# The depthwise convolution of a Mamba layer as diagonal matmuls on TensorE instead of multiply-adds on VectorE

## The chip, the cores and the metric

One Trainium2 chip, one core of it. The metric is the device time of one execution in microseconds (us). The time before is the median of three runs; the profile shows one further execution.

## The reference, cut to what matters

Four layers one after another on 8 sequences of 512 tokens and 256 channels, each followed by a layer norm: a Mamba layer, a mixture of experts, a Mamba layer with other weights, a butterfly feed-forward. The change is inside the two Mamba layers:

```python
xz = jnp.einsum('bld,ed->ble', hidden_states, in_proj_w)
x, z = jnp.split(xz, 2, axis=-1)                 # 512 inner channels each
xc = jnp.transpose(x, (0, 2, 1))
conv = jax.lax.conv_general_dilated(xc, kern, ..., padding=[(D_CONV - 1, 0)],
                                    feature_group_count=D_INNER)   # D_CONV = 4, one kernel per channel
u = jax.nn.silu(conv + conv1d_b[None, :, None])
x_dbl = jnp.einsum('bld,rd->blr', ut, x_proj_w)  # dt_low, B, C
delta = jax.nn.softplus(dt_low @ dt_proj_w.T + dt_proj_b)
# scan over 512 tokens, 16 states per channel: h = exp(delta*A)*h + delta*B*u ; y = sum_n h*C
out_z = (y + ut * D_param) * jax.nn.silu(z)
```

So `conv[t] = w[3]*x[t] + w[2]*x[t-1] + w[1]*x[t-2] + w[0]*x[t-3]`, channel by channel.

## The kernel before, in words

The 512 inner channels lie in four chunks of 128 partitions (`C` = 4), tokens along the free dimension (`L` = 512), all in fp32. A batch (sequence) `g` is worked through in 32 steps: step `s` is chunk `s // 8` and two of the 16 states. There are 16 batches, 8 for each of the two Mamba layers.

In a step, ScalarE makes the decays (`decays`, lines 627 and 629, three instructions) in one of two halves of `ring` in PSUM, GpSimd makes the input terms (`dbu`, L460, four buffers), VectorE runs the scan over both states (L1098, in place in `ring`) and multiplies by C (`read_out`, L1108, into one of two halves of `prod`), and TensorE adds the two halves up into `y` by a product with the identity (`state_sum`, L862). `decays(s)` waits until `read_out(s-2)` is done; `read_out(s)` waits until `state_sum(s-2)` is done; `state_sum(s)` waits for `read_out(s)`. At steps 8, 16, 24, and at step 0 of the next batch, VectorE multiplies the finished chunk of `y` by the gate (`gate`, L1115), behind that step's `read_out`. The gate at step 16 waits for `state_sum(15)`, which completes chunk 1. At step 7 VectorE also takes the statistics of the norm of the batch before.

The preparation of batch `g+1` is woven into the steps of batch `g` by hand-written tables. Each engine is a queue in order, and the pieces stand behind the step's own work:

```python
PE_AT = dict(out=(1, 2, 3, 4), T=(5, 7), X=(8, 8, 10, 11), xdbl=16, dt=(18, 18, 19, 19), Z=(23, 24, 25, 26))
ACT_AT = dict(xT=(7, 9), u_init=(10, 11, 13, 14), norm=18, u=17, xdbl=19, delta=21, z=(27, 28, 29, 30), zs=31)
DVE_AT = dict(gate=0, res=(4, 6), stats=7, conv=(10, 11, 13, 14))
POOL_AT = dict(norm=16, delta=27)
```

The pieces: transpose of x (`pre_T`, L802), copied out by ScalarE (`pre_xT`, L577); input projection of a chunk (`pre_X`, L811, two products) into one of the two PSUM banks `pj`; `u_init` on ScalarE (L584: tap 3 and bias, into `u`); `conv` on VectorE (L1088: three multiply-adds per chunk, reading `pj` shifted, adding into `u`); Silu over `u` (`pre_u`, L589); projection to dt_low, B and C (`pre_xdbl`, L818, four products), copied by ScalarE (L595); `pre_dt` (L827, one product per chunk); softplus on ScalarE (`pre_delta`: two instructions per chunk, L604 and L605, then Exp L608 and Ln L610 over all chunks); the last sum of it on GpSimd (`add_tail`, L442); the z projection (`gate_Z`, L836), copied (`take_z`, L615) and put through Silu (`gate_z`, L619).

The first batch of each layer has nothing to hide behind: its preparation runs as a chain before step 0. In layer 1 (that is, the second Mamba layer) VectorE and GpSimd are then still at work on the gathers, sums and norms of the experts' rows (L1290, L1130, L1141; L513, L431); GpSimd comes to `add_tail` only when the norm of all eight batches is behind it.

Of the kernel before, what the change touches and what calls it, by code (L numbers as in the profile page):

```python
# [5 lines left out]
ALU = mybir.AluOpType  # L6
# [10 lines left out]
def build(nc, hbm, out):  # L17
# [23 lines left out]
    with ctx:  # L41
# [3 lines left out]
        def sem(name):  # L45
            return ctx.enter_context(nc.semaphore(name))
# [37 lines left out]
        with ExitStack() as own:  # L84
            def sb1(name, shape, dt=FP32):
                return own.enter_context(nc.sbuf_tensor(name, shape, dt))
            yz = sb1("yz", [P, 2, C, L])
            xT = sb1("xT", [P, K, L])
            u = sb1("u", [P, 2, C, L])
            delta = sb1("delta", [P, 2, C, L])  # L90
            du = sb1("du", [P, C, L])
            xd_row = sb1("xd_row", [2 * N + RMAX, L])
            rows_bc = sb1("rows_bc", [P, N, 2, L])
            dbu = sb1("dbu", [P, DBU, 2, L])
# [83 lines left out]
        a_exp, a_ready, skip_made = sem("a_exp"), sem("a_ready"), sem("skip_made")  # L178
        xT_ps, xT_sb = sem("xT_ps"), sem("xT_sb")
        xin_ps, xin_sb = sem("xin_ps"), sem("xin_sb")  # L180
        conv_tap, u_ready = sem("conv_tap"), sem("u_ready")
        xdbl_ps, xdbl_sb, bc_stored = sem("xdbl_ps"), sem("xdbl_sb"), sem("bc_stored")
        bc_loaded = [sem(f"bc_loaded{j}") for j in range(PAIRS)]
        dt_ps, dt_sb, sp_exp, ln_ready = sem("dt_ps"), sem("dt_sb"), sem("sp_exp"), sem("ln_ready")
# [40 lines left out]
        def half(t, g):  # L225

            return t[:, g % 2, :, :]
# [12 lines left out]

        PE_AT = dict(out=(1, 2, 3, 4), T=(5, 7), X=(8, 8, 10, 11), xdbl=16, dt=(18, 18, 19, 19), Z=(23, 24, 25, 26))
        ACT_AT = dict(xT=(7, 9), u_init=(10, 11, 13, 14), norm=18, u=17, xdbl=19, delta=21, z=(27, 28, 29, 30), zs=31)
        DVE_AT = dict(gate=0, res=(4, 6), stats=7, conv=(10, 11, 13, 14))
        POOL_AT = dict(norm=16, delta=27)

        block = ctx.enter_context(nc.Block())

# [161 lines left out]
        def _(pool):  # L411
# [49 lines left out]
                                        in1=rows_bc[:, 2 * j:2 * j + 2, 0, :], op=ALU.mult).then_inc(dbu_made, 1)  # L461

            def mamba(lay):
                add_tail(lay * B)
                for b in range(B):
                    g = b + lay * B
                    for s in range(STEPS):
                        if b and s == POOL_AT["norm"]:
                            norm_power(g - 1 + lay * B, True)
                        if b < B - 1 and s == POOL_AT["delta"]:  # L470
                            add_tail(g + 1)
                        if s % PAIRS == 0:
                            chunk_du(g, s // PAIRS)
                        input_terms(g, s)
                norm_power(2 * lay * B + B - 1)
# [97 lines left out]
        def _(act):  # L573
# [2 lines left out]
                ge(act, z_ps, C * g)  # L576
                nc.scalar.activation(xT[:, k, :], pj[:, k, :], ACT.Copy).then_inc(xT_sb, 1)  # L577

            def u_init(g, c):

                act.wait_ge(xin_ps, C * g + c + 1)
                ge(act, du_ready, C * (g - 1))
                ge(act, y_summed, STEPS * (g - 1))
                nc.scalar.activation(half(u, g)[:, c, :], pj[:, c % 2, :], ACT.Identity,  # L584
                                     scale=conv_w[:, c, PAD:PAD + 1], bias=chan[:, 0, c:c + 1]).then_inc(xin_sb, 1)

            def pre_u(g):
                act.wait_ge(conv_tap, C * PAD * (g + 1))
                nc.scalar.activation(half(u, g), half(u, g), ACT.Silu).then_inc(u_ready, 1)  # L589

            def pre_xdbl(g, R):
# [49 lines left out]
            def mamba(lay):  # L641
                R = RANKS[lay]
                g = lay * B
                act.wait_ge(w_loaded, 16 * W_DMAS * (lay + 1))
                ge(act, a_ready, lay)
                nc.scalar.activation(a_neg[:, :, :], a_log[:, :, :], ACT.Exp).then_inc(a_exp, 1)
                act.wait_ge(ident_made, 1)
                for c in range(C):
                    nc.scalar.activation(skip[:, c, :], ident[:, :], ACT.Copy,
                                         scale=chan[:, 2, c:c + 1]).then_inc(skip_made, 1)  # L650
                if lay:
                    act.wait_ge(dense_stored, 32)
                for k in range(K):
                    pre_xT(g, k)
                for c in range(C):
                    u_init(g, c)
                pre_u(g)
                pre_xdbl(g, R)
                pre_delta(g)
                act.wait_ge(a_ready, lay + 1)  # L660

                for b in range(B):
                    g = b + lay * B
                    for s in range(STEPS):
                        decays(g, s)
                        if b == 0:
                            if 4 <= s < 4 + C:
                                take_z(g, s - 4)
                            if s == 4 + C:
                                gate_z(g)  # L670
                        if b < B - 1:
                            for k in range(K):
                                if s == ACT_AT["xT"][k]:
                                    pre_xT(g + 1, k)
                            for c in range(C):
                                if s == ACT_AT["u_init"][c]:
                                    u_init(g + 1, c)
                            if s == ACT_AT["u"]:
                                pre_u(g + 1)
                            if s == ACT_AT["xdbl"]:  # L680
                                pre_xdbl(g + 1, R)
                            if s == ACT_AT["delta"]:
                                pre_delta(g + 1)
                            for c in range(C):
                                if s == ACT_AT["z"][c]:
                                    take_z(g + 1, c)
                            if s == ACT_AT["zs"]:
                                gate_z(g + 1)
                        if b and s == ACT_AT["norm"]:
                            normalise(b - 1, g - 1 + lay * B)  # L690
# [98 lines left out]
        def _(pe):  # L789
# [16 lines left out]
            def pre_X(g, c):  # L806
                pe.wait_ge(xT_sb, K * (g + 1))
                if c >= 2:
                    pe.wait_ge(conv_tap, PAD * (C * g + c - 1))
                for k in range(K):  # L810
                    i = nc.tensor.matmul(pj[:, c % 2, :], w_in[:, k, c * P:(c + 1) * P], xT[:, k, :],  # L811
                                         start=(k == 0), stop=(k == K - 1))
                i.then_inc(xin_ps, 1)

            def pre_xdbl(g, R):
                pe.wait_ge(u_ready, g + 1)
# [49 lines left out]
            def mamba(lay):  # L866
# [2 lines left out]
                pe.wait_ge(w_loaded, 16 * W_DMAS * (lay + 1))  # L869
                for k in range(K):  # L870
                    pre_T(g, k)
                for c in range(C):
                    pre_X(g, c)
                pre_xdbl(g, R)
                for c in range(C):
                    pre_dt(g, R, c)

                for b in range(B):
                    g = b + lay * B
                    for s in range(STEPS):  # L880
# [7 lines left out]
                        if b < B - 1:  # L888
                            for k in range(K):
                                if s == PE_AT["T"][k]:  # L890
                                    pre_T(g + 1, k)
                            for c in range(C):
                                if s == PE_AT["X"][c]:
                                    pre_X(g + 1, c)
                            if s == PE_AT["xdbl"]:
                                pre_xdbl(g + 1, R)
                            for c in range(C):
                                if s == PE_AT["dt"][c]:
                                    pre_dt(g + 1, R, c)
                            for c in range(C):  # L900
                                if s == PE_AT["Z"][c]:
                                    gate_Z(g + 1, c)
# [176 lines left out]

        @block.vector  # L1080
        def _(dve):
            def conv(g, c):

                dve.wait_ge(xin_sb, C * g + c + 1)
                for k in range(1, PAD + 1):
                    if k > 1:
                        dve.wait_ge(conv_tap, PAD * (C * g + c) + k - 1)
                    nc.vector.scalar_tensor_tensor(  # L1088
                        out=half(u, g)[:, c, k:L], in0=pj[:, c % 2, 0:L - k],
                        scalar=conv_w[:, c, PAD - k:PAD - k + 1], in1=half(u, g)[:, c, k:L],  # L1090
                        op0=ALU.mult, op1=ALU.add).then_inc(conv_tap, 1)

            def scan(g, s):

                dve.wait_ge(dA_ready, STEPS * g + s + 1)
# [48 lines left out]
            def mamba(lay):  # L1144
# [3 lines left out]
                nc.vector.tensor_scalar(a_neg[:, :, :], a_neg[:, :, :], -1.0, None, ALU.mult).then_inc(a_ready, 1)  # L1148
                if lay:
                    norm_experts(0, 1)  # L1150
                for c in range(C):
                    conv(g, c)
                if lay:
                    norm_experts(1, B // 2 - 1)
                    norm_expert(B - 1, 0, 0)
# [1 line left out]
                for b in range(B):  # L1157
                    g = b + lay * B
                    for s in range(STEPS):
                        scan(g, s)  # L1160
                        read_out(g, s)
                        if s % PAIRS == DVE_AT["gate"]:
                            if s:
                                gate(g, s // PAIRS - 1)
                            elif b:
                                gate(g - 1, C - 1)
                        if b < B - 1:
                            for c in range(C):
                                if s == DVE_AT["conv"][c]:
                                    conv(g + 1, c)  # L1170
# [239 lines left out]
```

## Time and profile before

| what | value |
|---|---|
| median of 3 runs | 2953.61 us (2948.73 to 2958.37) |
| the profiled execution: its time, its span | 2953.89 us, 2952.1 us |
| TensorE (matmul) busy | 2220.4 us, 75% |
| VectorE busy | 2151.1 us, 73% |
| GpSimd busy | 1604.0 us, 54% |
| ScalarE busy | 1328.8 us, 45% |
| mean granted TensorE clock | 0.91 of full speed |

The span is the time from the first to the last instruction of the profiled execution. Busy shares are means over stages that differ: two Mamba layers (about 50 to 1115 us and 1640 to 2705 us), the experts between them, the feed-forward behind. Matmul records overlap one another, so TensorE's busy time is larger than the time in which it could have done the same work back to back.

### The profile page before, as it was taken

What the parts mean: (1) busy time and instruction counts of PE and PEld (TensorE: products, weight loads), DVE (VectorE), ACT (ScalarE), POOL (GpSimd) and SP (SyncE); (2) the same over time, 40 slices, a digit from 0 to 9 for tenths busy, and PEclk for the clock granted to TensorE, in tenths of its full rate; (3) what the DMA queues carried; (4) which work ended last, traced back from release to release, by engine and by line L of the source; (5) the groups of instructions that cost most, each with busy time, mean ns of one, the idle gap of its engine ahead of it and who ended that gap; (6) DMA issues with size and microseconds to landing.
All of it is one profiled execution on the core that took longest, in us unless ns stands there. A gap on an engine that the chain in (4) does not pass through costs nothing.

```text
span 2952.1 us, 21200 instructions
## 1 busy us (share of the span) xinstructions
PE 2220.4 (75%) x6232; PEld 1148.7 (39%) x6232; DVE 2151.1 (73%) x1791; ACT 1328.8 (45%) x2392; POOL 1604.0 (54%) x893
## 2 busy tenths in 40 slices
PE   4876777777777756499995577777776777767998
PEld 1332323232332326388882223233332323223665
DVE  3988989898988993100025889898988989896222
ACT  4555454646455441122233454646555454643221
POOL 3665766666665761783004766666665766663000
PEclk7998999999998996699997789889999999899999
DMA  7020302203030304586643211303030312201000
GB/s 277 1 114 1 114 30 86 87 29 115 1 114 1 114 0 140 205 303 219 197 155 105 102 65 51 114 1 115 1 114 2 114 39 76 97 19 54 36 36 22
DMA packets 99455, 255.72 MB, mean 87 GB/s; under 512 B 17041, under 2 KB 68625, under 8 KB 80674
## 3 DMA queue, kind: packets, MB, share of 16 engines
q1 hardware_dynamic: 93122, 227.37, 21.7%
q0 software_dynamic: 6240, 27.27, 2.5%
q8 instruction: 40, 0.66, 0.1%
q14 instruction: 53, 0.43, 0.0%
HBM read 222.63 MB, written 23.59 MB: 83 GB/s over the span
## 4 chain that ended last, share of the span: by engine, by line
PE 39%; DVE 36%; issue 13%; ACT 8%; POOL 2%; DMA 1%; DVEq 0%; PEld 0%; SPq 0%; POOLq 0%; PEldq 0%; ACTq 0%
DVE ring L1098 25%; PE y L862 11%; PE pj L981 5%; DVE prod L1108 5%; PE pj L1060 4%; DVE u L1088 3%; PE ring L968 3%; PE y L968 3%; PE y L860 2%; ACT ring L629 2%; PE ring L1047 2%; PE y L1047 2%; PE pj L836 2%; PE pj L818 2%; PE pj L827 1%
## 5 line engine op out<-in xcount | busy, mean ns | idle before, releaser
L460 POOL TENSOR_TENSOR dbu<-du,rows_bc 128x1024 f32<-128x1024 f32 x512 | 1205.0, 2358 | 704.0 <-DVE ring L1098 698.9
L862 PE MATMUL y<-prod,ident 128*128 128x512 f32 x2048 | 1077.6, 656 | 463.1 <-DVE prod L1108 461.9
L1098 DVE TENSOR_TENSOR_SCAN ring<-ring,dbu 128x1024 f32<-128x1024 f32 x512 | 1171.4, 2288 | 152.0 <-ACT ring L629 116.5
L862 PEld LDWEIGHTS y<-prod,ident 128*128 128x128 f32 x2048 | 387.7, 203 | 1082.4 <-DVE prod L1108 706.1
L629 ACT ACTIVATE ring<-delta,a_neg 128x512 f32<-128x512 f32 (+1 forms) x1024 | 657.7, 673 | 0.6
L1108 DVE TENSOR_TENSOR prod<-ring,rows_bc 128x1024 f32<-128x1024 f32 x512 | 626.6, 1224 | 20.5 <-PE y L862 3.0
L627 ACT ACTIVATE ring<-zero_col 128x1 f32<-128x1 f32 x512 | 87.1, 170 | 881.2 <-DVE prod L1108 864.4
L1263 DVE TENSOR_TENSOR yt<-pj,b 128x512 f32<-128x512 f32 x23 | 15.9, 692 | 330.6 <-PE pj L981 330.6
L860 PE MATMUL y<-u,skip 128*128 128x512 f32 x128 | 81.3, 721 | 132.7 <-DVE prod L1108 132.7
L981 PE MATMUL pj<-w,hid 128*128 128x256 f32 x736 | 162.7, 379 | 0.0
L430 POOL TENSOR_SCALAR ve<-mv 128x4 f32<-128x4 f32 x32 | 7.4, 231 | 277.4 <-DVE mv L1134 276.3
L1088 DVE SCALAR_TENSOR_TENSOR u<-pj,conv_w,u 128x511 f32<-128x511 f32 (+2 forms) x192 | 143.0, 746 | 15.4 <-ACT u L584 10.9
L513 POOL DMA_INDIRECT prod<-y_sorted,dest x32 | 32.3, 1009 | 219.7 <-DMA y_sorted<-yt 210.9
L981 PEld LDWEIGHTS pj<-w,hid 128*128 128x128 f32 x736 | 138.1, 190 | 17.9
L811 PE MATMUL pj<-xT,w_in 128*128 128x512 f32 x256 | 128.2, 636 | 15.9 <-DVE u L1088 14.0
L1341 DVE TENSOR_TENSOR x<-x,pj 128x512 f32 x16 | 11.0, 688 | 160.3 <-PE pj L1060 160.3
L846 PE MATMUL pj<-w_out,yz 128*128 128x256 f32 x512 | 120.2, 379 | 1.6 <-DVE yz L1115 1.6
L836 PE MATMUL pj<-xT,w_in 128*128 128x512 f32 x256 | 120.5, 593 | 0.0
L717 ACT ACTIVATE hid<-ring,b 128x256 f32<-128x256 f32 x92 | 38.6, 471 | 168.9 <-PE ring L968 168.9
L846 PEld LDWEIGHTS pj<-w_out,yz 128*128 128x128 f32 x512 | 97.1, 190 | 40.2 <-issue 26.8
L1060 PE MATMUL pj<-f_down,f_hid 128*128 128x256 f32 x512 | 111.8, 379 | 0.0
L442 POOL TENSOR_TENSOR delta<-delta,yz 128x512 f32<-128x512 f32 x64 | 79.2, 1272 | 49.7 <-ACT yz L610 49.7
(147 smaller groups left out, 2167.3 us busy)
## 6 DMA issues: line engine op xcount, KB each, us to landing
rows_bc<-xdbl_scratch SPq DMA_DIRECT2D x128, 1024.0 KB, 4.7
w<-in_W SPq DMA_DIRECT2D x46, 1024.0 KB, 5.7
bf_w<-in_up_w POOLq DMA_DIRECT2D x7, 1024.0 KB, 6.5
bf_w<-in_down_w POOLq DMA_DIRECT2D x7, 1024.0 KB, 7.0
x_sorted<-zero_row SPq DMA_DIRECT2D x1, 5888.0 KB, 28.7
xg<-x_sorted SPq DMA_DIRECT2D x23, 256.0 KB, 5.8
y_sorted<-yt SPq DMA_DIRECT2D x23, 256.0 KB, 5.9
g_rows<-x SPq DMA_DIRECT2D x8, 512.0 KB, 3.0
```

Of the source, the lines that this page charges most:

```text
L460: nc.gpsimd.tensor_tensor(out=dbu[:, s % DBU, :, :], in0=du[:, c:c + 1, :].broadcast_to([P, 2, L]), in1=rows_bc[:, 2 * j:2 * j + 2, 0, :], ...
L629: a = nc.scalar.activation(ring[:, s % 2, i, i:L], half(delta, g)[:, c, i:L], ACT.Exp, scale=a_neg[:, c, 2 * j + i:2 * j + i + 1])
L836: i = nc.tensor.matmul(pj[:, c % 2, :], w_in[:, k, DI + c * P:DI + (c + 1) * P], xT[:, k, :], start=(k == 0), stop=(k == K - 1))
L846: m = nc.tensor.matmul(pj[:, i // 2, (i % 2) * D:(i % 2 + 1) * D], half(yz, g)[:, c, i * P:(i + 1) * P], w_out[:, c, :], start=(c == 0), s ...
L860: nc.tensor.matmul(y[:, c % 2, :], skip[:, c, :], half(u, g)[:, c, :], start=True, stop=False)
L862: m = nc.tensor.matmul(y[:, c % 2, :], ident[:, :], prod[:, s % 2, i, :], start=False, stop=(j == PAIRS - 1 and i == 1))
L968: m = nc.tensor.matmul(banks[2 + f // 2][:, (f % 2) * TS:(f % 2 + 1) * TS], w1[:, s, k, f * P:(f + 1) * P], xgT[:, k, :], start=(k == 0), ...
L981: m = nc.tensor.matmul(banks[6 + s][:, r * D:(r + 1) * D], hid[:, f, r * P:(r + 1) * P], w2[:, s, f, :], start=(f == 0), stop=(f == FB - 1))
L1060: m = nc.tensor.matmul(banks[6 + i // 2][:, (i % 2) * D:(i % 2 + 1) * D], f_hid[:, f, i * P:(i + 1) * P], f_down[:, f, :], start=(f == 0), ...
L1088: nc.vector.scalar_tensor_tensor(out=half(u, g)[:, c, k:L], in0=pj[:, c % 2, 0:L - k], scalar=conv_w[:, c, PAD - k:PAD - k + 1], in1=half( ...
L1098: nc.vector.tensor_tensor_scan(out=h, data0=h, data1=flat(dbu[:, s % DBU, :, :]), initial=0.0, op0=ALU.mult, op1=ALU.add).then_inc(scan_do ...
L1108: nc.vector.tensor_tensor(out=prod[:, s % 2, :, :], in0=ring[:, s % 2, :, :], in1=rows_bc[:, 2 * j:2 * j + 2, 1, :], op=ALU.mult).then_inc ...
```

## The change

In `mamba`, GpSimd builds once per layer, ahead of `add_tail`, 16 diagonal matrices `taps` (identity times tap weight, 4 chunks by 4 taps, 128x128 each) in one instruction of 128x2048 elements. For each chunk ScalarE now copies the input projection out of PSUM into `xs` (`take_x`), TensorE multiplies the four diagonal matrices by `xs` shifted by 0 to 3 columns and adds up in the same PSUM bank (`conv`), and ScalarE moves the result with the bias into `u` (`take_conv`). VectorE's `conv` and ScalarE's `u_init` are gone. The tables are set anew.

```diff
-        PE_AT = dict(out=(1, 2, 3, 4), T=(5, 7), X=(8, 8, 10, 11), xdbl=16, dt=(18, 18, 19, 19), Z=(23, 24, 25, 26))
-        ACT_AT = dict(xT=(7, 9), u_init=(10, 11, 13, 14), norm=18, u=17, xdbl=19, delta=21, z=(27, 28, 29, 30), zs=31)
-        DVE_AT = dict(gate=0, res=(4, 6), stats=7, conv=(10, 11, 13, 14))
-        POOL_AT = dict(norm=16, delta=27)
+        PE_AT = dict(out=(1, 2, 3, 4), T=(5, 6), X=(8, 8, 12, 12), conv=(10, 10, 14, 14), xdbl=18,
+                     dt=(20, 20, 21, 21), Z=(24, 25, 26, 27))
+        ACT_AT = dict(xT=(7, 8), x=(10, 10, 14, 14), conv=(12, 13, 16, 17), norm=19, u=18, xdbl=20, delta=22,
+                      z=(28, 29, 30, 31), zs=31)
+        DVE_AT = dict(gate=0, res=(4, 6), stats=7)
+        POOL_AT = dict(norm=16, delta=28)
...
             def mamba(lay):        # GpSimd
+                pool.wait_ge(ident_made, 1)
+                pool.wait_ge(w_loaded, 16 * W_DMAS * (lay + 1))
+                if lay:
+                    pool.wait_ge(dense_stored, 32)
+                shape = [P, C * DCONV, P]
+                nc.gpsimd.tensor_tensor(out=taps..., in0=ident...broadcast_to(shape),
+                                        in1=conv_w...broadcast_to(shape), op=ALU.mult).then_inc(taps_made, 1)
                 add_tail(lay * B)
...
-            def u_init(g, c):
+            def take_x(g, c):
                 act.wait_ge(xin_ps, C * g + c + 1)
+                ge(act, conv_ps, C * g + c - 1)
+                nc.scalar.activation(xs[:, c % 2, :], pj[:, c % 2, :], ACT.Copy).then_inc(xin_sb, 1)
+
+            def take_conv(g, c):
+                act.wait_ge(conv_ps, C * g + c + 1)
                 ge(act, du_ready, C * (g - 1))
                 ge(act, y_summed, STEPS * (g - 1))
                 nc.scalar.activation(half(u, g)[:, c, :], pj[:, c % 2, :], ACT.Identity,
-                                     scale=conv_w[:, c, PAD:PAD + 1], bias=chan[:, 0, c:c + 1]).then_inc(xin_sb, 1)
+                                     bias=chan[:, 0, c:c + 1]).then_inc(conv_sb, 1)
...
             def pre_X(g, c):
                 pe.wait_ge(xT_sb, K * (g + 1))
                 if c >= 2:
-                    pe.wait_ge(conv_tap, PAD * (C * g + c - 1))
+                    pe.wait_ge(conv_sb, C * g + c - 1)
...
+            def conv(g, c):
+                pe.wait_ge(taps_made, g // B + 1)
+                pe.wait_ge(xin_sb, C * g + c + 1)
+                for k in range(DCONV):
+                    i = nc.tensor.matmul(pj[:, c % 2, k:L], taps[:, c, PAD - k, :], xs[:, c % 2, 0:L - k],
+                                         start=(k == 0), stop=(k == PAD))
+                i.then_inc(conv_ps, 1)
...
-            def conv(g, c):        # VectorE
-                dve.wait_ge(xin_sb, C * g + c + 1)
-                for k in range(1, PAD + 1):
-                    if k > 1:
-                        dve.wait_ge(conv_tap, PAD * (C * g + c) + k - 1)
-                    nc.vector.scalar_tensor_tensor(
-                        out=half(u, g)[:, c, k:L], in0=pj[:, c % 2, 0:L - k],
-                        scalar=conv_w[:, c, PAD - k:PAD - k + 1], in1=half(u, g)[:, c, k:L],
-                        op0=ALU.mult, op1=ALU.add).then_inc(conv_tap, 1)
```

Ahead of step 0 of a layer, TensorE's order becomes X of chunks 0 and 1, `conv` of 0 and 1, X of 2 and 3, `conv` of 2 and 3, and ScalarE's `take_x` and `take_conv` follow it in the same pairs.

## Rows read from the trace of the kernel before

**Rows 1.** The page's chain of work that ended last, shares by engine.

```profile
PE 39%; DVE 36%; issue 13%; ACT 8%; POOL 2%; DMA 1%; DVEq 0%; PEld 0%; SPq 0%; POOLq 0%; PEldq 0%; ACTq 0%
```

**Rows 2.** Windows view, one batch: stretch, length, PE, PEld, DVE, ACT, POOL busy, clock, DMA.

```profile
535.25:668.25 133.00, 97.89 (x225) 40.05 (x226) 123.79 (x91) 72.64 (x130) 86.77 (x45) 0.94 0.17 64
```

**Rows 3.** Groups of instructions, whole kernel: count, busy us, mean ns, idle before.

```profile
L1088 DVE SCALAR_TENSOR_TENSOR u<-pj,conv_w,u 128x511 f32<-128x511 f32 (+2 forms) x192 | 143.0, 746 | 15.4 <-ACT u L584 10.9
...
L460 POOL TENSOR_TENSOR dbu<-du,rows_bc 128x1024 f32<-128x1024 f32 x512 | 1205.0, 2358 | 704.0 <-DVE ring L1098 698.9
...
L615 ACT ACTIVATE yz<-pj 128x512 f32<-128x512 f32 x64 | 36.8, 576 | 4.0 <-PE pj L836 4.0
...
L589 ACT ACT_TABLE_LOAD x16 | 20.5, 1283 | 0.3
```

**Rows 4.** Timeline of VectorE, batch of layer 0: start, duration, instruction, idle before.

```profile
593.38 2.30 DVE L1098 TENSOR_TENSOR_SCAN ring<-ring,dbu 128x1024 f32<-128x1024 f32 x1 [0.42 <-ACT ring L629]
...
626.92 1.23 DVE L1108 TENSOR_TENSOR prod<-ring,rows_bc 128x1024 f32<-128x1024 f32 x1
...
665.27 0.68 DVE L1115 TENSOR_TENSOR yz<-y,yz 128x512 f32<-128x512 f32 x1
...
676.26 2.29 DVE L1098 TENSOR_TENSOR_SCAN ring<-ring,dbu 128x1024 f32<-128x1024 f32 x1
...
679.72 2.29 DVE L1098 TENSOR_TENSOR_SCAN ring<-ring,dbu 128x1024 f32<-128x1024 f32 x1
...
690.64 2.30 DVE L1098 TENSOR_TENSOR_SCAN ring<-ring,dbu 128x1024 f32<-128x1024 f32 x1 [7.37 <-ACT ring L629]
```

**Rows 5.** Timeline of TensorE, the same batch (each fp32 product is two records).

```profile
632.20 3.97 PE L811 MATMUL pj<-xT,w_in 128*128 128x512 f32 x8
636.01 3.60 PE L862 MATMUL y<-prod,ident 128*128 128x512 f32 x8
639.45 1.88 PE L811 MATMUL pj<-xT,w_in 128*128 128x512 f32 x4
...
668.18 3.63 PE L818 MATMUL pj<-u,w_x 128*48 128x512 f32 x8
...
679.20 2.14 PE L827 MATMUL pj<-xd_row,w_dt 16*128 16x512 f32 x4
```

**Rows 6.** Timeline of ScalarE, the same batch.

```profile
677.71 0.67 ACT L604 ACTIVATE yz<-pj,chan 128x512 f32<-128x512 f32 x1
...
680.36 0.69 ACT L604 ACTIVATE yz<-pj,chan 128x512 f32<-128x512 f32 x1 [0.25 <-PE pj L827]
...
682.81 1.91 ACT L608 ACTIVATE yz<-yz 128x2048 f32<-128x2048 f32 x1
```

**Rows 7.** Timeline, all engines, start of layer 0.

```profile
13.71 6.09 PE L811 MATMUL pj<-xT,w_in 128*128 128x512 f32 x8 [0.69 <-ACT xT L577]
...
28.27 1.91 ACT L589 ACTIVATE u<-u 128x2048 f32<-128x2048 f32 x1 [1.08 <-DVE u L1088]
```

**Rows 8.** Timeline, all engines, start of layer 1.

```profile
1585.53 1.67 DVE L1290 SCALAR_TENSOR_TENSOR x<-prod,w_top,x 128x256 f32<-128x256 f32 x4 [2.29 <-DMA prod<-y_sorted,dest]
...
1592.38 1.67 DVE L1290 SCALAR_TENSOR_TENSOR x<-prod,w_top,x 128x256 f32<-128x256 f32 x4 [2.15 <-DMA prod<-y_sorted,dest]
...
1595.27 4.53 DVE L1088 SCALAR_TENSOR_TENSOR u<-pj,conv_w,u 128x511 f32<-128x511 f32 x6
...
1606.89 1.91 ACT L589 ACTIVATE u<-u 128x2048 f32<-128x2048 f32 x1 [1.10 <-DVE u L1088]
...
1626.09 1.91 ACT L610 ACTIVATE yz<-yz 128x2048 f32<-128x2048 f32 x1
...
1635.37 1.67 DVE L1290 SCALAR_TENSOR_TENSOR x<-prod,w_top,x 128x256 f32 x4 [2.54 <-DMA prod<-y_sorted,dest]
...
1641.47 5.07 POOL L442 TENSOR_TENSOR delta<-delta,yz 128x512 f32<-128x512 f32 x4
...
1650.34 2.30 DVE L1098 TENSOR_TENSOR_SCAN ring<-ring,dbu 128x1024 f32<-128x1024 f32 x1 [3.65 <-POOL dbu L460]
```

More of the change, by code:

```diff
@@ L89, in build @@
             u = sb1("u", [P, 2, C, L])
+            taps = sb1("taps", [P, C, DCONV, P])
+            xs = sb1("xs", [P, 2, L])
             delta = sb1("delta", [P, 2, C, L])
@@ L180, in build @@
         xin_ps, xin_sb = sem("xin_ps"), sem("xin_sb")
-        conv_tap, u_ready = sem("conv_tap"), sem("u_ready")
+        taps_made, conv_ps, conv_sb, u_ready = sem("taps_made"), sem("conv_ps"), sem("conv_sb"), sem("u_ready")
         xdbl_ps, xdbl_sb, bc_stored = sem("xdbl_ps"), sem("xdbl_sb"), sem("bc_stored")
@@ L463, in mamba @@
             def mamba(lay):
+                pool.wait_ge(ident_made, 1)
[3 more added lines that the diff above has]
+                shape = [P, C * DCONV, P]
+                nc.gpsimd.tensor_tensor(
+                    out=taps[:, :, :, :].rearrange("p c k o -> p (c k) o"),
+                    in0=ident[:, :].rearrange("p (a o) -> p a o", a=1).broadcast_to(shape),
+                    in1=conv_w[:, :, :].rearrange("p c k -> p (c k)").rearrange("p (m a) -> p m a", a=1).broadcast_to(shape),
+                    op=ALU.mult).then_inc(taps_made, 1)
                 add_tail(lay * B)
@@ L584, in u_init @@
                 nc.scalar.activation(half(u, g)[:, c, :], pj[:, c % 2, :], ACT.Identity,
-                                     scale=conv_w[:, c, PAD:PAD + 1], bias=chan[:, 0, c:c + 1]).then_inc(xin_sb, 1)
+                                     bias=chan[:, 0, c:c + 1]).then_inc(conv_sb, 1)
             def pre_u(g):
-                act.wait_ge(conv_tap, C * PAD * (g + 1))
+                act.wait_ge(conv_sb, C * (g + 1))
                 nc.scalar.activation(half(u, g), half(u, g), ACT.Silu).then_inc(u_ready, 1)
@@ L654, in mamba @@
                     pre_xT(g, k)
-                for c in range(C):
-                    u_init(g, c)
+                for c in range(0, C, 2):
+                    take_x(g, c)
+                    take_x(g, c + 1)
+                    take_conv(g, c)
+                    take_conv(g, c + 1)
                 pre_u(g)
@@ L675, in mamba @@
                             for c in range(C):
-                                if s == ACT_AT["u_init"][c]:
-                                    u_init(g + 1, c)
+                                if s == ACT_AT["x"][c]:
+                                    take_x(g + 1, c)
+                            for c in range(C):
+                                if s == ACT_AT["conv"][c]:
+                                    take_conv(g + 1, c)
                             if s == ACT_AT["u"]:
@@ L871, in mamba @@
                     pre_T(g, k)
-                for c in range(C):
+                for c in range(0, C, 2):
                     pre_X(g, c)
+                    pre_X(g, c + 1)
+                    conv(g, c)
+                    conv(g, c + 1)
                 pre_xdbl(g, R)
@@ L894, in mamba @@
                                     pre_X(g + 1, c)
+                            for c in range(C):
+                                if s == PE_AT["conv"][c]:
+                                    conv(g + 1, c)
                             if s == PE_AT["xdbl"]:
@@ L1150, in mamba @@
                     norm_experts(0, 1)
-                for c in range(C):
-                    conv(g, c)
                 if lay:
@@ L1166, in mamba @@
                                 gate(g - 1, C - 1)
[L1167 to L1170, printed above, removed]
                         if b:
```

## The prediction

> **What bounds the kernel now.** I read the chain that ended last first: it is shared by TensorE and VectorE [rows 1], so neither engine's total alone will tell what an edit is worth. I therefore cut the two Mamba layers into batches with the windows view. One batch lasts 133.0 us, of which VectorE is busy for 123.8, matmuls for 97.9, ScalarE for 72.6 [rows 2]. VectorE sets the pace, one step each 3.46 us (676.26 to 679.72 [rows 4]), and most of what it waits for is one stall of 7.37 us each batch, behind the softplus of the next batch on ScalarE, plus 0.42 us at step 0 [rows 4]. Last I read the timelines of the three engines over the steps in which the convolution stands, since each is a queue in order.
>
> **What is removed.** 192 multiply-adds on VectorE, 143.0 us, that is 2.23 us a chunk and 8.9 us a batch [rows 3]. In 14 batches (7 next-batches in each layer) they stand in VectorE's own path: at face value 14 x 8.9 = 125 us. The other two sets are in the preparations ahead of a layer. ScalarE's u_init goes too, replaced by take_conv.
>
> **What TensorE gets.** Four products of 512 columns a chunk. An fp32 product is two records. Eight records took 3.44 us (636.01 to 639.45 [rows 5]), so a record costs 0.43 us, a product 0.86, the convolution of a chunk 3.44 and that of a batch 13.8 us. The products are 512 to 509 columns wide, write PSUM shifted by up to three elements and load a new weight each; the input projection does that last thing at the same 0.43 (L811 in rows 5), the shift no row shows. I bound a record from 0.43 to the 0.76 of the slow burst at the start of the layer (8 in 6.09 us [rows 7]), and take 0.43, as the engine is busy without a gap here.
>
> **Steps 8 to 16, the decisive stretch.** In absolute times of the batch in rows 4 and 5: VectorE's read_out(8) starts at 626.92. TensorE sums step 8 and comes to X of chunks 0 and 1 at 632.20, done at 636.01; nothing ahead of that is changed but one transpose, a step earlier. From there its queue up to state_sum(15) now holds: state_sum 9 to 15, seven times 1.72 = 12.0; X of chunks 2 and 3, 3.4; four convolutions, 13.8. Together 29.2 us, so it ends at 665.25 if TensorE never waits. It doesn't: the copies and takes of ScalarE come in time (copy of chunk 0 at 635.0, wanted at 639.4; take_conv(1) done by 647.2, X of chunk 3 wanted at about 651.5; copies of chunks 2 and 3 by 653.9, wanted at 656.7 and 660.1), and the prod halves are full ahead of it. VectorE's gate at step 16 needs state_sum(15), so it can't start before about 665.4. Before it started at 665.27 [rows 4]. The 8.9 us that VectorE no longer works, it waits, in pieces: at step 11 for decays that stand behind both take_x, at step 13 for state_sum(11), at step 15 for decays again, and at the gate. TensorE has become the bound of this stretch. Saving here: 0, with +0.2 us.
>
> **The steps behind it, each moved later.** Silu at ScalarE's step 18 just fits. Step by step at 3.46 us, scan(19) comes at 673.0 (before 672.8). The copy of x_dbl at ScalarE's step 20 waits for the four products of TensorE's step 18, which take 3.56 us as before [rows 5] and end at about 678.4; decays(21) are ready at 680.4 where VectorE wants them at 680.0: +0.4. Then dt. Before, TensorE had the products of chunks 0 and 1 ready at its step 18, three steps ahead of ScalarE's step 21, and ScalarE waited 0.25 us for them in all (680.36 [rows 6]); it took 5.1 us from 677.71 to the Exp at 682.81. Now they are at 20, 20, 21, 21 against ScalarE's 22, one step less of lead. With read_out(20) ending at 680.0: state_sum(20) to 681.8, dt(0) to 682.7, while ScalarE is ready at 681.7, a wait of 1.15 us; dt(2) stands behind state_sum(21), which needs read_out(21) at 684.0, so it ends at 686.6 while ScalarE is ready at 685.15, a wait of 1.65. That is 2.8 where 0.25 was, so the stall of 7.37 becomes 9.9: +2.5. At step 31 the copy of z of chunk 3 (0.58 us [rows 3]) now shares the step with the Silu, and the 0.42 us ahead of step 0 becomes 1.0: +0.5. The sum for a batch is 0.2 + 0.4 + 2.5 + 0.5 = +3.6 us; 14 of them +50 us.
>
> **The start of layer 0.** Before, Silu began at 28.27. X of chunks 0 and 1 ends at 13.71 + 6.09 = 19.8 [rows 7]. The taps are there: 2048 elements at twice 2.36 us of L460 [rows 3] are 4.7 us, begun while TensorE transposes. Behind 19.8 come conv 0 and 1, X 2 and 3, conv 2 and 3: 40 records x 0.43 = 17.2, to 37.0. Then take_conv (0.67), 0.2 of signal and a table load of 1.28 [rows 3] that VectorE's taps used to hide: Silu at 39.15, +10.9 us, all on the path.
>
> **The start of layer 1.** Here the wait moves to GpSimd. The taps stand in its queue behind the norms of all eight expert batches, and no convolution can start before them; in the kernel before, VectorE did its first one at 1595.27 [rows 8]. What is queued behind: Silu, x_dbl, dt, softplus. Without the multiply-adds, VectorE's expert sums keep the pace of 6.85 us a batch (1585.53 to 1592.38) and the eighth comes at about 1619.8 instead of 1635.37; GpSimd, which reached add_tail at 1641.47, is free at 1625.9, and the taps are made at 1630.6. The 40 records take 17.2 us and 2.6 more for eight at the slow pace (6.09 less 3.44): 1650.4. With 0.2, 0.67 and 1.28 again, Silu starts at 1652.6, against 1606.89: 45.7 later. Ln ended at 1628.0 (1626.09 + 1.91), now 1673.7, and add_tail starts there instead of at 1641.47: +32.3 us for step 0, which was at 1650.34.
>
> **The sum.** 50 + 11 + 32 = 93. On the profiled execution's 2953.9 us that makes 3047. The median of the runs is 0.3 us below it, so it stays 3047.
>
> **A rule that speaks for the change.** By the Trainium skill (Perfetto Trace Analysis, Identifying the Most-Contended Engine) the engine with the highest occupancy is the one to relieve first; within a batch that is VectorE with 123.8 of 133.0 us [rows 2], and the row bears the rule out as far as it goes. By it the 8.9 us a batch would come back, which is the first rival below.
>
> **The rivals.**
> *The saving arrives (faster).* If TensorE did a record of these products in about half the 0.43 us, or ran well ahead, the gate would not wait. Then a batch gives back 8.9 less the 3.4 of the later tables, 5.5 x 14 = 77 us; with +43 of the two starts the time is 2920; and 2872 if the tables cost nothing either. It decides as soon as the queue of 29.2 us shrinks by more than about 6. For it: VectorE is the busiest engine. Against: that queue is filled with records whose price the rows show. Chance 0.08.
> *Only the starts cost.* ScalarE's waits for dt are absorbed and a batch stays at 133: 2954 + 43 = 2997. For it: the lateness of dt comes out of a schedule of tenths of us. Against: the order of the queues is fixed. 0.13.
> *Slow clock.* In a stretch with gaps the clock is granted in part at its lower level, and a record costs up to 0.76. All 32 records of a batch at that would be 32 x 0.33 x 14 = +148, 3195; a third to a half of it 3100 to 3120. For it: the burst of rows 7. Against: the new queue has fewer gaps than the old. 0.11.
> *The starts cost little and batches gain slightly,* about 2954: 0.04.
> The forecast itself, 3015 to 3080 with the bounds of its terms: 0.64.
>
> **Range and chances.** The range has to reach down to the second rival and up to a part of the third: 2985 to 3100 leaves about 0.2 out. 0.3% of this time is 9 us, about what a measurement can tell. Faster 0.08, same 0.03, slower 0.89.
>
> **What would show it.** VectorE's busy time down by 143 us while the span grows; at the gate of step 16 an idle time ended by state_sum (L862 before), several us, where there was none; TensorE busy without a gap from X of chunk 0 to state_sum(15), at 0.43 us a record; a batch of 136 to 137 us; the stall behind the softplus at about 9.9 us and one step later; waits of ScalarE for dt in every batch; step 0 of layer 0 at about 71 (before 60.0) and GpSimd's taps in layer 1 at 1625 to 1631, with nothing of L1088's kind until then. I am wrong if batches come out under 133 us, which would mean that TensorE's queue is not what holds the gate, or if the records are slower than 0.43, which adds 1.6 us a batch for each 0.05 in the convolution's alone.

## The result, and the profile after

| | us |
|---|---|
| before | 2952.53 median of 4 (2948.73 to 2958.37) |
| after | 3044.06 median of 4 (3038.88 to 3047.45) |
| ratio | 1.0307, 95% interval 1.0284 to 1.0329: slower |
| predicted | 3047, range 2985 to 3100 |

VectorE works 130 us less and the kernel is 91.5 us slower. The page of the changed kernel, first its busy times, then the chain that ended last (answers to [rows 1]):

```profile
PE 2397.8 (79%) x6744; PEld 1254.2 (41%) x6744; DVE 2021.4 (66%) x1599; ACT 1356.6 (45%) x2456; POOL 1608.5 (53%) x895
...
PE 52%; DVE 24%; issue 13%; ACT 7%; POOL 3%; DMA 1%; DVEq 0%; SPq 0%; PEld 0%; POOLq 0%; ACTq 0%; PEldq 0%
```

Before, TensorE and VectorE had 39% and 36% of that chain; now it is 52% and 24%. The work has been taken off one engine of a shared path and put on the other. The windows view of one batch, from gate of step 8 to gate of step 8, in the columns of rows 2:

```profile
376.03:513.42 137.39, 111.01 (x256) 48.21 (x256) 115.65 (x80) 74.44 (x133) 86.68 (x45) 0.92 0.16 62
```

Against [rows 2]: VectorE 8.1 us less, matmuls 13.1 more, and the batch 4.4 us longer. Where VectorE stood idle in that batch, from its timeline (start, duration, instruction, idle before it in brackets):

```profile
376.03 0.68 DVE L1144 TENSOR_TENSOR yz<-y,yz 128x512 f32<-128x512 f32 x1
...
386.08 2.30 DVE L1127 TENSOR_TENSOR_SCAN ring<-ring,dbu 128x1024 f32<-128x1024 f32 x1 [2.45 <-ACT ring L649]
...
396.24 1.22 DVE L1137 TENSOR_TENSOR prod<-ring,rows_bc 128x1024 f32<-128x1024 f32 x1 [0.91 <-PE y L896]
...
403.23 2.30 DVE L1127 TENSOR_TENSOR_SCAN ring<-ring,dbu 128x1024 f32<-128x1024 f32 x1 [2.30 <-ACT ring L649]
...
413.32 0.69 DVE L1144 TENSOR_TENSOR yz<-y,yz 128x512 f32<-128x512 f32 x1 [3.07 <-PE y L896]
...
428.48 2.30 DVE L1127 TENSOR_TENSOR_SCAN ring<-ring,dbu 128x1024 f32<-128x1024 f32 x1 [0.62 <-ACT ring L649]
...
445.44 2.30 DVE L1127 TENSOR_TENSOR_SCAN ring<-ring,dbu 128x1024 f32<-128x1024 f32 x1 [9.94 <-ACT ring L649]
...
452.87 0.69 DVE L1144 TENSOR_TENSOR yz<-y,yz 128x512 f32<-128x512 f32 x1 [0.41 <-PE y L896]
...
478.73 2.30 DVE L1127 TENSOR_TENSOR_SCAN ring<-ring,dbu 128x1024 f32<-128x1024 f32 x1 [0.94 <-ACT ring L649]
```

The first four waits, 2.45 + 0.91 + 2.30 + 3.07 = 8.7 us, lie between the gates of steps 8 and 16 and are, to 0.2 us, the 8.9 us of multiply-adds that are gone; that stretch lasts 37.3 us, as before (665.27 less 628.06, the two gates there, is 37.2). The other four belong to the later tables: before, there were 7.37 and 0.42 [rows 4]. The two products of dt for which ScalarE waits in its softplus, before for 0.25 us in all [rows 6], now cost it 1.57 and 1.41 us:

```profile
431.34 0.69 ACT L624 ACTIVATE yz<-pj,chan 128x512 f32<-128x512 f32 x1 [1.57 <-PE pj L861]
...
435.17 0.69 ACT L624 ACTIVATE yz<-pj,chan 128x512 f32<-128x512 f32 x1 [1.41 <-PE pj L861]
```

TensorE's timeline over the first stretch:

```profile
380.54 3.60 PE L837 MATMUL pj<-xT,w_in 128*128 128x512 f32 x8
383.98 3.60 PE L896 MATMUL y<-prod,ident 128*128 128x512 f32 x8
387.41 7.01 PE L845 MATMUL pj<-xs,taps 128*128 128x512 f32 x16
394.25 3.60 PE L896 MATMUL y<-prod,ident 128*128 128x512 f32 x8
397.69 3.60 PE L837 MATMUL pj<-xT,w_in 128*128 128x512 f32 x8
401.12 3.60 PE L896 MATMUL y<-prod,ident 128*128 128x512 f32 x8
404.56 7.01 PE L845 MATMUL pj<-xs,taps 128*128 128x512 f32 x16
411.40 1.88 PE L896 MATMUL y<-prod,ident 128*128 128x512 f32 x4
413.12 1.02 PE L894 MATMUL y<-u,skip 128*128 128x512 f32 x2
```

No row has an idle time in brackets. From the end of X of chunks 0 and 1 (383.98) to the end of state_sum(15) (413.12) it is 29.14 us, and VectorE's gate starts 0.2 later, at 413.32.

The starts of the two layers. Of layer 0, VectorE's scan of step 0; of layer 1, the taps, the first convolution, Silu, add_tail and the scan of step 0 (answers to [rows 7] and [rows 8]):

```profile
70.21 2.30 DVE L1127 TENSOR_TENSOR_SCAN ring<-ring,dbu 128x1024 f32<-128x1024 f32 x1 [55.65 <-POOL dbu L464]
...
1656.21 3.61 POOL L473 TENSOR_TENSOR taps<-ident,conv_w 128x2048 f32<-128x2048 f32 x1
...
1659.87 8.91 PE L845 MATMUL pj<-xs,taps 128*128 128x512 f32 x16 [39.09 <-POOL taps L473]
...
1681.09 1.91 ACT L609 ACTIVATE u<-u 128x2048 f32<-128x2048 f32 x1
...
1703.27 4.92 POOL L446 TENSOR_TENSOR delta<-delta,yz 128x512 f32<-128x512 f32 x4 [43.46 <-ACT yz L630]
...
1711.94 2.30 DVE L1127 TENSOR_TENSOR_SCAN ring<-ring,dbu 128x1024 f32<-128x1024 f32 x1 [51.01 <-POOL dbu L464]
```

Step 0 of layer 0 is 10.2 us later than before (60.01). Step 0 of layer 1 is 61.6 us later than in [rows 8]; 33.5 of these were there already at the last gate of layer 0 (1113.75 before, 1147.25 now), so the start of layer 1 adds 28.1. TensorE waits 39 us there for the taps. Put together, from the gates of step 8: +10.2 at the first start, +23.3 in seven batches of layer 0, +28.1, +28.5 in seven of layer 1, 90.1 in all, of 90.1 in the span.

### The profile page after: what moved, and what is told of

The parts are those of the page before. It is cut to its first block, busy times and chain, and to the rows that moved or that the text cites. A ratio compares the mean times of both kernels' runs of the same rounds, so it can differ in the third digit from the quotient of the medians.

```text
span 3042.2 us, 22226 instructions
## 1 busy us (share of the span) xinstructions
PE 2397.8 (79%) x6744; PEld 1254.2 (41%) x6744; DVE 2021.4 (66%) x1599; ACT 1356.6 (45%) x2456; POOL 1608.5 (53%) x895
## 4 chain that ended last, share of the span: by engine, by line
PE 52%; DVE 24%; issue 13%; ACT 7%; POOL 3%; DMA 1%; DVEq 0%; SPq 0%; PEld 0%; POOLq 0%; ACTq 0%; PEldq 0%
DVE ring L1127 18%; PE y L896 15%; PE pj L845 6%; PE pj L1021 5%; PE pj L1100 4%; DVE prod L1137 3%; PE pj L837 3%; PE ring L1008 3%; PE y L1008 3%; PE pj L870 2%; ACT ring L649 2%; PE ring L1087 2%; PE y L1087 2%; PE y L894 2%; PE pj L852 2%
## 5 line engine op out<-in xcount | busy, mean ns | idle before, releaser
L1127 DVE TENSOR_TENSOR_SCAN ring<-ring,dbu 128x1024 f32<-128x1024 f32 x512 | 1171.6, 2288 | 338.9 <-ACT ring L649 232.3
L896 PE MATMUL y<-prod,ident 128*128 128x512 f32 x2048 | 1039.1, 637 | 362.0 <-DVE prod L1137 361.6
L1137 DVE TENSOR_TENSOR prod<-ring,rows_bc 128x1024 f32<-128x1024 f32 x512 | 626.8, 1224 | 30.0 <-PE y L896 12.8
L845 PE MATMUL pj<-xs,taps 128*128 128x512 f32 (+3 forms) x512 | 226.2, 595 | 39.1 <-POOL taps L473 39.1
L894 PE MATMUL y<-u,skip 128*128 128x512 f32 x128 | 94.1, 826 | 126.5 <-DVE prod L1137 126.5
L845 PEld LDWEIGHTS pj<-xs,taps 128*128 128x128 f32 x512 | 97.9, 191 | 162.5 <-issue 122.6
L604 ACT ACTIVATE u<-pj,chan 128x512 f32<-128x512 f32 x64 | 44.0, 687 | 207.8 <-PE pj L845 207.8
L837 PE MATMUL pj<-xT,w_in 128*128 128x512 f32 x256 | 120.8, 616 | 1.4 <-ACT xT L591 1.4
L870 PE MATMUL pj<-xT,w_in 128*128 128x512 f32 x256 | 120.9, 595 | 0.0
```

The lines of the kernel that those rows point to most:

```text
L845: i = nc.tensor.matmul(pj[:, c % 2, k:L], taps[:, c, PAD - k, :], xs[:, c % 2, 0:L - k], start=(k == 0), stop=(k == PAD))
L870: i = nc.tensor.matmul(pj[:, c % 2, :], w_in[:, k, DI + c * P:DI + (c + 1) * P], xT[:, k, :], start=(k == 0), stop=(k == K - 1))
L894: nc.tensor.matmul(y[:, c % 2, :], skip[:, c, :], half(u, g)[:, c, :], start=True, stop=False)
L896: m = nc.tensor.matmul(y[:, c % 2, :], ident[:, :], prod[:, s % 2, i, :], start=False, stop=(j == PAIRS - 1 and i == 1))
L1127: nc.vector.tensor_tensor_scan(out=h, data0=h, data1=flat(dbu[:, s % DBU, :, :]), initial=0.0, op0=ALU.mult, op1=ALU.add).then_inc(scan_do ...
L1137: nc.vector.tensor_tensor(out=prod[:, s % 2, :, :], in0=ring[:, s % 2, :, :], in1=rows_bc[:, 2 * j:2 * j + 2, 1, :], op=ALU.mult).then_inc ...
```

## The experiments

Two theories stand against each other for the batch. Theory A, that of the prediction: the volume in TensorE's queue between steps 8 and 16 takes back what VectorE saves, and the later tables cost more on top. The rival: the hand-overs through ScalarE (take_x, take_conv) hold the path, and the tables are harmless. For the start of layer 1: the taps behind the norms, or the chain behind them.

**Only the later tables, on the kernel before.**

```diff
-PE_AT:  xdbl=16, dt=(18, 18, 19, 19), Z=(23, 24, 25, 26)
+PE_AT:  xdbl=18, dt=(20, 20, 21, 21), Z=(24, 25, 26, 27)
-ACT_AT: norm=18, u=17, xdbl=19, delta=21, z=(27, 28, 29, 30)      POOL_AT: delta=27
+ACT_AT: norm=19, u=18, xdbl=20, delta=22, z=(28, 29, 30, 31)      POOL_AT: delta=28
```

> The kernel before, with the convolution left on VectorE and only the later steps of the new tables (u 18, norm 19, x_dbl 18/20, dt 20, 20, 21, 21, delta 22, Z and z one step later). Theory A (the later tables cost by themselves, above all dt, which now comes behind the step that ScalarE needs it at): the stall behind the softplus goes from 7.4 to about 9.9 us, the one at step 0 from 0.4 to 1.0, +3.4 us a batch in 14 batches, about 3000 us. Rival (the tables are harmless, all of the loss is in the matmuls): 2953 us, stall 7.4.

Measured: 3007.9 us, ratio 1.0173 (1.0156 to 1.0190): the later tables alone cost 53 to 55 us. VectorE's timeline in one batch:

```profile
419.03 2.30 DVE L1098 TENSOR_TENSOR_SCAN ring<-ring,dbu 128x1024 f32<-128x1024 f32 x1 [0.62 <-ACT ring L629]
435.99 2.30 DVE L1098 TENSOR_TENSOR_SCAN ring<-ring,dbu 128x1024 f32<-128x1024 f32 x1 [9.94 <-ACT ring L629]
443.42 0.69 DVE L1115 TENSOR_TENSOR yz<-y,yz 128x512 f32<-128x512 f32 x1 [0.41 <-PE y L862]
469.28 2.30 DVE L1098 TENSOR_TENSOR_SCAN ring<-ring,dbu 128x1024 f32<-128x1024 f32 x1 [0.93 <-ACT ring L629]
```

These are, to 0.01 us, the last four waits of the changed kernel's batch, with no convolution on TensorE at all. All of it lies in the 14 batches, 55 us in sum, where the changed kernel's 14 batches cost 52: there the products themselves neither gained nor lost time. The expectation was 8 us short. It lacked the 0.41 at the gate of step 24, which nine of the 14 batches have (4 us); the rest is that the stall is not 9.94 everywhere. In one batch of layer 1 it is 11.95, behind four dt records of 3.78 us instead of 1.98.

**One product of four.** The kernel leaves out the products of taps 0 to 2, everything else stays.

```diff
-                for k in range(DCONV):
+                for k in range(1):
                     i = nc.tensor.matmul(pj[:, c % 2, k:L], taps[:, c, PAD - k, :], xs[:, c % 2, 0:L - k],
-                                         start=(k == 0), stop=(k == PAD))
+                                         start=(k == 0), stop=(k == 0))
```

> The changed kernel with one of the four products of each chunk's convolution, taps 0 to 2 left out of the computation; every hand-over, copy and table stays. Theory A (volume of TensorE's queue between step 8 and step 16 is what ate VectorE's saving): 10.3 us less in that queue, the wait at the gate of step 16 and at step 13 are gone, a short wait at step 11 stays; -5.5 us a batch, -77 in 14, and 24 records fewer ahead of each layer, -10.3 each: about 2946 us. Rival (the hand-overs through ScalarE, take_x and take_conv, hold the path, whatever TensorE does): only the two starts get shorter, about 3023 us.

Measured: 2947.2 us (nine runs, 2936.7 to 2949.2), ratio 0.9965 (0.9950 to 0.9981), where theory A expected 2946 and the rival 3023. The waits of VectorE, total over the kernel with their count and the longest, first of the changed kernel, then of this one (the gate is `yz<-y,yz`):

```profile
DVE yz L1144 <- PE y L896: 52.5, 30, 3.1
```

```profile
DVE yz L1144 <- PE y L896: 9.9, 16, 2.1
```

The wait at the gate of step 16, 3.07 us in each of the 14 batches, is gone (the 9.9 us that are left stand at other gates), hand-overs being the same. Part of the path does go by hand-overs, as the rival says: the batches are 131 to 134 us long, not the 128.5 that 137.4 less 8.9 would be. The wait at step 11, which theory A expected to be short, is the largest of the stretch:

```profile
366.07 2.30 DVE L1127 TENSOR_TENSOR_SCAN ring<-ring,dbu 128x1024 f32<-128x1024 f32 x1 [3.75 <-ACT ring L649]
```

The decays of step 11 stand behind both take_x in ScalarE's queue, and these wait for X of chunks 0 and 1 on TensorE.

**The taps of layer 1 early.** The diagonal matrices of layer 1 are built behind the gather of the third expert batch, and no longer in `mamba` (that part of the diff is left out here).

```diff
             for e in range(B):
                 norm_power(B + e)
                 if e + 2 < B:
                     pool.wait_ge(gathered_added, e + 1)
                     gather(e + 2)
+                    if e == 0:
+                        make_taps(1)      # the same waits and the same instruction as in mamba(1)
```

> The changed kernel with the taps of layer 1 built by GpSimd behind the gather of the third expert batch instead of behind all eight norms. Theory A (the start of layer 1 waits for the taps): the convolution starts at about 1621 instead of 1660, add_tail at about 1662 instead of 1703, -41 us: about 3003 us. Rival (the start is held by the chain x_dbl, dt, softplus and the reload of clocks and tables anyway, or the gathers get late by the 3.6 us of the taps): less than -15 us, above 3029.

Measured: 3002.2 us, ratio 1.0160 (1.0143 to 1.0177), 42 us less than the changed kernel. The timeline of layer 1's start:

```profile
1615.43 3.62 POOL L473 TENSOR_TENSOR taps<-ident,conv_w 128x2048 f32<-128x2048 f32 x1
...
1621.35 7.01 PE L851 MATMUL pj<-xs,taps 128*128 128x512 f32 x16
...
1664.67 5.07 POOL L446 TENSOR_TENSOR delta<-delta,yz 128x512 f32<-128x512 f32 x4
```

The convolution comes 38.5 us earlier, add_tail 38.6. The queue place of the taps was the whole of that start's loss and more.

**dt one step earlier.**

```diff
-                     dt=(20, 20, 21, 21), Z=(24, 25, 26, 27))
+                     dt=(19, 19, 20, 20), Z=(24, 25, 26, 27))
```

> The changed kernel with dt at TensorE's steps 19, 19, 20, 20 instead of 20, 20, 21, 21; nothing else. Theory A (2.5 us of each batch's loss is ScalarE waiting for dt): ScalarE's waits for dt vanish, the stall goes from 9.9 back to about 7.4, -2.5 us in 14 batches, -35: about 3009 us. Rival (the stall is longer because the slow clock follows a longer gap, or because TensorE's backlog only moves elsewhere): within 10 us of 3044.

Measured: 3008.6 us, ratio 1.0177 (1.0160 to 1.0194), 35 less than the changed kernel. The stall behind the softplus:

```profile
439.87 2.30 DVE L1127 TENSOR_TENSOR_SCAN ring<-ring,dbu 128x1024 f32<-128x1024 f32 x1 [8.14 <-ACT ring L649]
```

From 9.94 to 8.14, not to 7.4: of ScalarE's two waits for dt one is left, 1.27 us, so 0.7 of the expected 2.5 us is missing. That the total came out as expected is luck. The batches are 133.9 to 135.6 us long against 137.2 to 139.8, on average 2.7 less: 1.9 between the gates of steps 16 and 24, and 0.7 between those of steps 8 and 16, where the edit changes nothing. There, in four of the 14 batches, TensorE sums step 8 at a granted clock of 1.00 (four records in 1.88 us) instead of about 0.57 (3.16 us in the batch shown above), its queue starts and ends that much earlier, and the stretch lasts 35.6 us instead of 37.3. Against that the start of layer 1 is 3.4 us longer, for which there is no cause shown.

**Both repairs.** The two edits above together.

> The changed kernel with both repairs, taps of layer 1 early and dt one step earlier. Theory A (the two losses are independent): 3044 - 42 - 35 = 2967 us, still not below the kernel before, since the queue of TensorE between steps 8 and 16 still takes back all that VectorE saves. Rival (the two overlap, or what was left was only these two): 2953 or less.

Measured: 2967.3 us, ratio 1.0045 (1.0028 to 1.0061). They add up to within 1 us, closer than the runs of one kernel agree with each other, and the kernel is still 0.3% to 0.6% slower than before: the convolution on TensorE has so far bought nothing.

**The same products spread out.** With the early taps, the tables only:

```diff
-        PE_AT = dict(out=(1, 2, 3, 4), T=(5, 6), X=(8, 8, 12, 12), conv=(10, 10, 14, 14), xdbl=18,
-                     dt=(20, 20, 21, 21), Z=(24, 25, 26, 27))
-        ACT_AT = dict(xT=(7, 8), x=(10, 10, 14, 14), conv=(12, 13, 16, 17), norm=19, u=18, xdbl=20, delta=22,
-                      z=(28, 29, 30, 31), zs=31)
+        PE_AT = dict(out=(1, 2, 3, 4), T=(5, 6), X=(7, 7, 12, 13), conv=(9, 10, 15, 16), xdbl=19,
+                     dt=(21, 21, 22, 22), Z=(25, 26, 27, 27))
+        ACT_AT = dict(xT=(7, 8), x=(10, 11, 15, 16), conv=(13, 14, 18, 20), norm=17, u=20, xdbl=22, delta=24,
+                      z=(28, 29, 30, 30), zs=31)
...
-        POOL_AT = dict(norm=16, delta=28)
+        POOL_AT = dict(norm=16, delta=29)
```

> The changed kernel with the early taps and tables that spread the same products: X at 7, 7, 12, 13, convolutions at 9, 10, 15, 16 (the last one and, by the order within a step, the one of step 15 behind state_sum(15)), the pieces behind them one or two steps later with the lead of dt kept. Nothing is removed. Theory A (the gate of step 16 waited for a queue; out of that stretch the products are hidden): the waits at the gate and at steps 11, 13 and 15 go, a batch takes about 126 us instead of 137, 14 of them -110 against the kernel before, +10 and -13 at the two starts: about 2841 us. Rival (TensorE or the hand-overs through ScalarE hold the batch wherever the products stand): 2960 us or more.

Measured: 2847.2 us, ratio 0.9639 (0.9623 to 0.9656). A stretch of the length of one batch, in the columns of rows 2:

```profile
460.00:586.30 126.30, 111.45 (x264) 49.41 (x264) 115.49 (x79) 74.88 (x133) 87.02 (x45) 0.95 0.17 67
```

The same work of both engines as in the changed kernel's batch, in 11.1 us less. Of these, 9.0 lie between the gates of steps 8 and 16 and 2.1 behind them, where the tables differ too. From gate to gate of steps 8 and 16 it is 28.3 us instead of 37.3, in all but the first batch of each layer, and that is also what the last batch of a layer takes, which prepares nothing: in this stretch the preparation is hidden entirely. VectorE's waits at the gates fall from 52.5 to:

```profile
DVE yz L1150 <- PE y L902: 7.6, 5, 2.1
```

**The softplus in four pieces, too.**

```diff
-ACT_AT: delta=24,                  z=(28, 29, 30, 30)
+ACT_AT: delta=(24, 25, 26, 27),    z=(29, 29, 30, 30)   # chunks 0 and 1; chunks 2 and 3; Exp; Ln
```

> The same with the softplus of the next batch cut into four pieces at ScalarE's steps 24 to 27 (two chunks, two chunks, Exp, Ln). Theory A, continued: the stall of 7.4 us becomes one of about 2.4 at the Ln with its two table loads; about 121 us a batch, about 2775 us. Rival (the later Ln makes add_tail on GpSimd, and with it z, late): 2830 or more.

Measured: 2763.2 us, ratio 0.9356 (0.9341 to 0.9372), the fastest version; most batches take 119.7 us.

**The softplus in four pieces, on the kernel before.** `delta=(21, 22, 23, 24)` there, nothing else.

> The kernel before, convolution on VectorE, with only the softplus cut into four pieces at ScalarE's steps 21 to 24. If the stall behind it is the largest wait of VectorE there, it falls from 7.4 to about 2.4 us: 14 x 5 = 70, about 2884 us. Rival (VectorE only waits elsewhere): about 2950. It also says what the convolution on TensorE is worth by itself: the run before this one minus this one.

Measured: 2839.8 us, ratio 0.9615 (0.9599 to 0.9631): 113 us, not 70. The stall is gone altogether, and a batch takes 126.0 us on average where it took 134.0. ScalarE's timeline at the Ln:

```profile
525.79 1.28 ACT L634 ACTIVATE ring<-delta,a_neg 128x512 f32<-128x512 f32 x2
527.09 1.28 ACT L615 ACT_TABLE_LOAD   x1
528.38 1.91 ACT L615 ACTIVATE yz<-yz 128x2048 f32<-128x2048 f32 x1
530.20 0.16 ACT L632 ACTIVATE ring<-zero_col 128x1 f32<-128x1 f32 x1
530.36 1.28 ACT L634 ACT_TABLE_LOAD   x1
```

and VectorE's waits for decays in the whole kernel, which were 116.5 us:

```profile
DVE ring L1104 <- ACT ring L634: 7.4, 16, 1.4
```

I had expected a block of ScalarE to fit only into the idle time of one step, about 2.1 us. By the rows it may be about twice that, an estimate: ScalarE begins decays(s) when read_out(s-2) ends, and decays(s+1) are wanted when read_out(s) ends, two steps of 3.46 us later. Two sets of decays take 2.8 of these 6.9 us, so a block of 4.1 us between them fits, and 0.6 more where a gate falls in. The Ln with its two table loads, 4.55 us from 527.09, stands at step 24, which has a gate, and just fits. Two other rows bear the estimate out. In the run before this one the Ln stands at step 27 without a gate, and VectorE waits 0.41 us behind it (4.55 less 4.1 is 0.45). In the kernel before, the whole softplus blocked ScalarE for 11.6 us, from 677.71 to the end of the decays' table load at 689.29; less 4.1 that is 7.5, and the stall was 7.37.

What the convolution on TensorE is worth by itself, once it is placed well, is the difference of the last two: 2839.8 - 2763.2 = 77 us, of the 125 that VectorE's busy time promised. That compares kernels of different tables, and the faster one also has the early taps. Most of the other 48 us lies in the batches: 126.0 us on average against 120.0, so 6.0 of the 8.9 us come back. A batch of the faster kernel holds about 3.0 us of waits of VectorE, 1.8 for decays in three places and 1.2 for dbu, where that of the other one holds 0.4 to 0.8. The largest two:

```profile
505.32 2.30 DVE L1139 TENSOR_TENSOR_SCAN ring<-ring,dbu 128x1024 f32<-128x1024 f32 x1 [0.97 <-ACT ring L660]
...
535.59 2.30 DVE L1139 TENSOR_TENSOR_SCAN ring<-ring,dbu 128x1024 f32<-128x1024 f32 x1 [1.19 <-POOL dbu L464]
```

The second is what the rival of the split on the spread tables warned of, add_tail late on GpSimd, in a small measure. The two starts together take 3 us more.

## Why the prediction was right, and where it was off

The forecast was 3047 and the median 3044. That the two agree to 3 us is partly luck, as misses of its terms cancel. The steps, against what was found:

*What is removed.* In the path it is the 8.9 us a batch that were predicted. VectorE's busy time over the whole kernel fell by 129.7 us and not by 143, so that sign did not come as written: 3.2 us are the longer negation shown at the end, and in a batch the busy time falls by 8.1 us where 8.9 are removed, for which no cause is shown.

*The record's price.* 0.43 us taken: 16 records, most of them with shifted output, take 7.01 us in the timeline, the last one's tail included. Right, and the shift cost nothing.

*The queue.* 29.2 us predicted, 29.14 measured, and the gate of step 16 0.2 us behind its end. The waits stand at steps 11, 13, 15 and at the gate, as listed. Shown as the cause by the run with one product and by the spread tables, not only by the coincidence of the numbers.

*The later tables.* +3.4 us a batch predicted, 4.1 measured in a batch without other disturbance (0.62 + 9.94 + 0.41 + 0.94, less 7.37 and 0.42). The mechanism is the predicted one, ScalarE waiting for dt, 2.98 us where 2.8 were reckoned. Decays of step 21 cost 0.62 instead of 0.4, and one term was put at nothing, the gate of step 24. Behind the longer stall TensorE takes its first records slowly, at a granted clock of 0.50, and VectorE waits 0.41 us there:

```profile
449.05 3.78 PE L896 MATMUL y<-prod,ident 128*128 128x512 f32 x4 [11.15 <-DVE prod L1137]
```

Ten of the 14 batches came to 137.2 to 137.4 us, against 133.0 in the batch that served as the pattern, +4.3; the other four took 138.4 to 139.8. Over the 14 batches it is 51.8 us and not 60, as eight of the batches of the kernel before were longer than 133.0 (133.8 to 136.7). On average a batch went from 134.0 to 137.7, +3.7: my +3.6 and the sum of 50 were right by luck, since the pattern batch was of the faster kind and the cost in such a batch, 3.6 where it is 4.3, was reckoned too small.

*The start of layer 0.* +10.9 predicted, +10.2 measured.

*The start of layer 1.* +32.3 predicted, +28.1 measured, the term of the sum that is most off. From the first gather to step 0 it is 114.4 us now (1597.54 to 1711.94) against 83.7 before (1566.61 to 1650.34), +30.7; the taps took 3.61 us and not 4.7, since a price scaled from L460 was too high for them, and the rest of these 1.6 us are tenths in both directions. The other 2.6 us lie between the last gate of layer 0 and the first gather, where nothing was changed; I have no cause for them.

*The rivals.* That the saving arrives was given 0.08, with the condition that TensorE's queue shrinks by more than about 6 us. The run with 10.3 us less in the queue, and the spread tables, do make the gate come early; that 6 us is the point where it turns was not tested, and with 10.3 less only part of the 8.9 us came back. The slow clock, given 0.11, came in places: in the 29 us of the queue the granted clock is 1.00, but ahead of X it is 0.57 and behind the stall 0.50, where four records take 3.58 us from the first start to the next instruction, 0.90 each and not 0.76. The burst of rows 7, from which I took 0.76, stands in a stretch whose granted clock is 1.00 in the windows view, so that row does not show what the rival needed. The rule for the first rival (the Trainium skill, Perfetto Trace Analysis, Identifying the Most-Contended Engine: relieve first the engine with the highest occupancy) did not pay here for the change as made, VectorE at 123.8 of 133.0 us notwithstanding, and it pays with the spread tables, with the same removal. The same page (Optimization Strategy) says to look for the engine's gaps "within the timestamps of the regime of interest" and for what releases them. The regime here is eight steps long, and in it the trace agrees: the gap of 3.07 us at the gate is released by state_sum, the end of 29.1 us of queue.

## What to carry to other kernels

Moving work from a busy engine to one with a lower busy share buys nothing if the receiving engine's queue is full in the very steps where the work is put. Add up the queue, in order, from the last point that is unchanged to the next one where the giving engine waits for it, and compare it with what there is now; here that sum was right to 0.1 us. When a table of due steps is shifted, check for each product how many steps it leads its consumer, and where a new producer stands in its queue: mending those two took back 77 us of the 91.5, and, with the taps built early, an edit of tables alone turned 1.6% slower into 3.6% faster.

## What the runs showed of the hardware

A tiny instruction of VectorE took as long as a large one of GpSimd beside it. At the start of layer 0 the negation of 128x64 elements, 0.19 us before, stands with 3.40 us beside the taps:

```profile
10.90 3.61 POOL L473 TENSOR_TENSOR taps<-ident,conv_w 128x2048 f32<-128x2048 f32 x1 [9.26 <-DMA w_out<-in_L_w_out]
...
11.16 3.40 DVE L1177 TENSOR_SCALAR a_neg<-a_neg 128x64 f32<-128x64 f32 x1 [11.16 <-ACT a_neg L666]
```

It ends at 14.56, just behind the taps at 14.51. Nothing waited for it here. The Trainium skill (SBUF — State Buffer, Summary: rules for kernel authors) has it that a VectorE instruction in its two-port mode, or one with two inputs in SBUF against a GpSimd instruction that reads SBUF, and the GpSimd instruction exclude each other: the one issued second is blocked until the first ends. These rows agree in the order and in the end; in which mode the negation ran no row shows. The scans and products of VectorE, which have one input in PSUM, kept their 2288 and 1224 ns beside dbu on GpSimd.
